# A graph-attention kernel: the 32-partition loads issued from two queues

### What does this kernel compute?

```python
Xp = einsum('bnf,fo->bno', x, W_a)
A = einsum('bno,bmo->bnm', Xp, Xp)
mag = norm(A, axis=2, keepdims=True)
A = A / (mag * swapaxes(mag, 1, 2))
e = where(A >= 0, A, -0.2 * A)
att = softmax(where(adj > 0, e, -9e15), axis=2)
x = layernorm(x + elu(einsum('bnm,bmf->bnf', att, x) + bias))
out = layernorm(x + einsum('bnm,bmo->bno', adj, x @ weight) + bias1)
```

### What was edited?

Each of the loads by 32 partitions (adj_quad, x_nat, x_rep) is issued for the lower two groups by SyncE and for the upper two by ScalarE, and each half has a semaphore of its own. On ScalarE the loads of adj_quad stand behind the leaky slope of the step after the one that freed the buffer, those of x_rep in steps 2 to 4 and those of x_nat in step 5; at the start ScalarE waits for its half of the first x and then issues eight loads ahead of its first copy. The upper half of the very last adj_quad stays with SyncE. adj_nat, the weights and the stores are issued as before.

```diff
@@ helpers, now for either queue
-        def load_x(eng, j, groups):
+        def load_x(eng, j, groups, landed):
 
             for q in groups:
-                eng.dma_start(x_nat[q * S:(q + 1) * S, j % RING, :, 0:F], rows(x, j, q, 0, T)).then_inc(x_in[j % RING], 16)
+                eng.dma_start(x_nat[q * S:(q + 1) * S, j % RING, :, 0:F], rows(x, j, q, 0, T)).then_inc(landed[j % RING], 16)
+
+        def load_rep(eng, j, s, groups, landed):
+
+            for a in groups:
+                eng.dma_start(x_rep[a * S:(a + 1) * S, s, :, 0:F], rows(x, j, (a + s + 1) % Q, 0, T)).then_inc(landed[s], 16)
...
+        def load_quad(eng, m, groups, landed):
+
+
+            if m >= QUAD:
+
+                eng.wait_ge(adjt_ready, m - QUAD + 1)
+            j, c = m // T, m % T
+            first = c % HT * QN + c // HT * P
+            for q in groups:
+                eng.dma_start(adj_quad[q * S:(q + 1) * S, m % QUAD],
+                              adj[j, first:first + P, q * QN:(q + 1) * QN]
+                              .rearrange("(b r) k -> r b k", r=S)).then_inc(landed[m % QUAD], 16)
@@ SyncE
-            load_x(sp, 0, (0, 2))
-
-            sp.wait_ge(x_in[0], Q * 16)
+            load_x(sp, 0, (0, 1), x_in)
+
+            sp.wait_ge(x_in[0], 2 * 16)
             load_nat(0)
             load_nat(1)
-            load_x(sp, 1, range(Q))
+            load_x(sp, 1, (0, 1), x_in)
             load_nat(2)
             for n in range(Q - 1):
-                load_rep(0, n)
-            load_quad(0)
+                load_rep(sp, 0, n, (0, 1), rep_in)
+            load_quad(sp, 0, (0, 1), quad_lower_in)
...
                         sp.wait_ge(h_part, (j - 1) * 2 * Q + Q + i + 1)
-                        load_rep(j, i - 1)
+                        load_rep(sp, j, i - 1, (0, 1), rep_in)
...
                         if m + QUAD < B * T:
-
-                            sp.wait_ge(adjt_ready, m + 1)
-                            load_quad(m + QUAD)
+                            load_quad(sp, m + QUAD, (0, 1), quad_lower_in)
+                            if m + QUAD == B * T - 1:
+
+                                load_quad(sp, m + QUAD, (2, 3), quad_upper_in)
...
-                        load_x(sp, j + 2, range(Q))
+                        load_x(sp, j + 2, (0, 1), x_in)
@@ TensorE (x_nat; x_rep alike)
-                pe.wait_ge(x_in[j % RING], (j // RING + 1) * Q * 16)
+                pe.wait_ge(x_in[j % RING], (j // RING + 1) * 2 * 16)
+                pe.wait_ge(x_upper_in[j % RING], (j // RING + 1) * 2 * 16)
@@ ScalarE
+            def upper_quads(k):
+
+                if k in (1, 2, 3):
+                    load_quad(act, k - 1, (2, 3), quad_upper_in)
+                for m in turns[k - 1] if k > 0 else ():
+                    if m + QUAD < B * T - 1:
+                        load_quad(act, m + QUAD, (2, 3), quad_upper_in)
+
             act.dma_start(wa_sb[:], w_a).then_inc(wa_in, 16)
-            load_x(act, 0, (1, 3))
+            load_x(act, 0, (2, 3), x_upper_in)
+
+            act.wait_ge(x_upper_in[0], 2 * 16)
+            load_x(act, 1, (2, 3), x_upper_in)
+            for n in range(Q - 1):
+                load_rep(act, 0, n, (2, 3), rep_upper_in)
 
             take_xT(0, 0)
...
+                if i == 4:
+                    load_x(act, 2, (2, 3), x_upper_in)
                 leaky(0, i)
+                upper_quads(i)
                 if i > 0:
                     exp_of_scores(0, i - 1)
...
                     leaky(j, i)
+                    upper_quads(j * T + i)
+                    if i in (2, 3, 4):
+
+                        act.wait_ge(h_part, (j - 1) * 2 * Q + Q + i)
+                        load_rep(act, j, i - 2, (2, 3), rep_upper_in)
+                    if i == 5 and j + 2 < B:
+
+                        act.wait_ge(x_used, j * 2)
+                        load_x(act, j + 2, (2, 3), x_upper_in)
@@ VectorE, transpose_adj
-                dve.wait_ge(quad_in[m % QUAD], (m // QUAD + 1) * Q * 16)
+                dve.wait_ge(quad_lower_in[m % QUAD], (m // QUAD + 1) * 2 * 16)
+                dve.wait_ge(quad_upper_in[m % QUAD], (m // QUAD + 1) * 2 * 16)
```

More of the change, by code:

```diff
@@ L157, in gnn_kernel @@
         nat_in = [sem(f"nat_in{r}") for r in range(NAT)]
-        quad_in = [sem(f"quad_in{r}") for r in range(QUAD)]
+        quad_lower_in = [sem(f"quad_lower_in{r}") for r in range(QUAD)]
+        quad_upper_in = [sem(f"quad_upper_in{r}") for r in range(QUAD)]
         x_in = [sem(f"x_in{r}") for r in range(RING)]
+        x_upper_in = [sem(f"x_upper_in{r}") for r in range(RING)]
         rep_in = [sem(f"rep_in{g}") for g in range(Q - 1)]
+        rep_upper_in = [sem(f"rep_upper_in{g}") for g in range(Q - 1)]
         out_done = [sem(f"out_done{g}") for g in range(2)]
@@ L214, in load_nat @@
                 sp.dma_start(adj_nat[:, k % NAT], adj[j, first_row(t):first_row(t) + P, :]).then_inc(nat_in[k % NAT], 16)
[L216 to L229, removed]
             def store_out(j, half):
@@ L264, in _ @@
                     if k in (2, 3):
-                        load_quad(k - 1)
+                        load_quad(sp, k - 1, (0, 1), quad_lower_in)
                     for m in turns[k] if k < B * T else ():
                         if m + QUAD < B * T:
-                            sp.wait_ge(adjt_ready, m + 1)
-                            load_quad(m + QUAD)
+                            load_quad(sp, m + QUAD, (0, 1), quad_lower_in)
+                            if m + QUAD == B * T - 1:
+                                load_quad(sp, m + QUAD, (2, 3), quad_upper_in)
                     if i == 4 and j + 2 < B:
@@ L393, in attend @@
                     if half == 0 and s > 0 and t == 0:
-                        pe.wait_ge(rep_in[s - 1], (j + 1) * Q * 16)
+                        pe.wait_ge(rep_in[s - 1], (j + 1) * 2 * 16)
+                        pe.wait_ge(rep_upper_in[s - 1], (j + 1) * 2 * 16)
                     for a in range(Q):
```

### Where does the old version spend its time?

The page is one execution under the profiler, slowest core; times in us unless marked ns, Lnnn a source line. Parts: engine busy times, 40 slices in busy tenths (PEclk is TensorE's granted clock), DMA queues, the critical chain, the costliest instruction groups (busy, mean ns, idle before and its releaser), DMA issues.

```text
span 455.1 us, 13560 instructions
## 1 busy us (share of the span) xinstructions
PE 412.3 (91%) x5585; PEld 324.7 (71%) x5585; DVE 382.1 (84%) x856; ACT 249.7 (55%) x410; POOL 104.1 (23%) x161
## 2 busy tenths in 40 slices
PE   8698898899989999799988999899999999979972
PEld 7587786867967697767966588776978577657631
DVE  1478899988899998998898988997899979988823
ACT  2285655664546664566547655476646645426242
POOL 0202011311014411260112510252112710132162
PEclk9798999999999999999999999999999999989987
DMA  6959269995897769996999969997698559951311
GB/s 191 233 190 248 90 170 243 248 252 158 222 245 210 213 177 263 239 239 177 239 233 220 204 178 263 254 231 180 198 249 219 187 152 223 244 128 48 95 46 46
DMA packets 90749, 89.24 MB, mean 196 GB/s; under 512 B 8256, under 2 KB 82496, under 8 KB 90688
## 3 DMA queue, kind: packets, MB, share of 16 engines
q1 hardware_dynamic: 89712, 87.92, 80.0%
q10 hardware_dynamic: 976, 0.46, 0.4%
HBM read 84.15 MB, written 4.19 MB: 194 GB/s over the span
## 4 chain that ended last, share of the span: by engine, by line
PE 57%; DVE 27%; ACT 6%; issue 6%; POOL 1%; DMA 1%; SPq 0%; DVEq 0%; POOLq 0%
PE h_ps L399 17%; PE bank_u L413 15%; DVE masked L784 6%; DVE p_t L794 6%; DVE adj_t L805 5%; PE s_ps L369 3%; PE s_ps L376 3%; PE s_ps L375 3%; ACT score L571 3%; PE s_ps L379 3%; PE bank_e L320 2%; DVE masked L778 2%; PE bank_e L350 2%; DVE h L846 2%; PE bank_e L413 2%
## 5 line engine op out<-in xcount | busy, mean ns | idle before, releaser
L575 ACT ACTIVATE masked<-masked,neg_max 128x1024 f32<-128x1024 f32 x64 | 73.6, 1150 | 80.5 <-DVE neg_max L784 80.5
L399 PE MATMUL h_ps<-x_rep,p_t 32*128 32x129 f32 x3072 | 100.6, 276 | 7.2 <-issue 7.2
L413 PE MATMUL bank_u<-adj_t,x 128*128 128x512 f32 x224 | 102.1, 603 | 3.7 <-ACT x L598 3.4
L784 DVE CUSTOM_DVE_ANT_0 masked<-score,masked 128x1024 f32<-128x1024 f32 x64 | 80.0, 1250 | 29.2 <-ACT score L571 28.6
L399 PEld LDWEIGHTS h_ps<-x_rep,p_t 32*128 32x128 f32 x3072 | 92.4, 188 | 16.9 <-issue 15.5
L571 ACT ACTIVATE score<-s_ps 128x1024 f32<-128x1024 f32 x64 | 65.4, 1022 | 56.9 <-PE s_ps L379 44.0
L805 DVE STREAM_TRANSPOSE adj_t<-adj_quad 128x1024 f32<-128x1024 f32 x64 | 78.1, 1228 | 1.9 <-DMA adj_quad<-in_adj_dram 1.7
L794 DVE STREAM_TRANSPOSE p_t<-masked 128x1024 f32<-128x1024 f32 x64 | 77.7, 1214 | 0.6
L413 PEld LDWEIGHTS bank_u<-adj_t,x 128*128 128x128 f32 x224 | 41.7, 194 | 49.2 <-issue 44.4
L712 POOL TENSOR_SCALAR var_eps<-mv 128x4 f32<-128x4 f32 x32 | 9.5, 297 | 210.3 <-DVE mv L835 210.0
L778 DVE TENSOR_SCALAR masked<-adj_nat 128x1024 f32<-128x1024 f32 x64 | 44.0, 688 | 7.1 <-DMA adj_nat<-in_adj_dram 2.4
(11 more groups left out here) (100 smaller groups left out, 516.6 us busy)
## 6 DMA issues: line engine op xcount, KB each, us to landing
adj_nat<-in_adj_dram SPq DMA_DIRECT2D x64, 512.0 KB, 6.7
adj_quad<-in_adj_dram SPq DMA_DIRECT2D x256, 128.0 KB, 4.2
x_rep<-in_x_dram SPq DMA_DIRECT2D x96, 128.0 KB, 4.8
x_nat<-in_x_dram SPq DMA_DIRECT2D x30, 128.0 KB, 5.0
out_dram<-z SPq DMA_DIRECT2D x56, 64.0 KB, 1.8
out_dram<-x1b SPq DMA_DIRECT2D x6, 64.0 KB, 1.7
x_nat<-in_x_dram ACTq DMA_DIRECT2D x2, 128.0 KB, 3.2
b_sb<-in_L_gnn_bias_dram SPq DMA_DIRECT2D x2, 64.0 KB, 5.7
```

The lines of the kernel that those rows point to most:

```text
L399: mm = pe.matmul(h_ps[:, a, 0:F + 1], p_t[group, half, (a + s) % Q * T + t, :], rows_x, start=(c == 0), stop=(c == C - 1))
L413: mm = pe.matmul(dst[:], x1[:, m, :], adj_t[:, (j * 2 + half) % RING, m, :], start=(m == 0), stop=(m == T - 1))
L575: nc.scalar.activation(masked[:, i % 2], masked[:, i % 2], ACT.Exp, scale=-1.0, bias=neg_max[:, j % 2, i:i + 1]).then_inc(exp_ready, 1)
L784: nc.vector.tensor_tensor_reduce(masked[:, i % 2], score[:, kept(i)], masked[:, i % 2], -1.0, TOP, ALU.add, ALU.min, neg_max[:, j % 2, i:i ...
```

### What were the times without the change?

| | |
|---|---|
| median of three runs | 454.54 us |
| the profiled execution, its own time | 456.91 us |
| its span in the profile | 455.1 us |
| TensorE (PE) busy | 412.3 us, 91% |
| VectorE (DVE) busy | 382.1 us, 84% |
| ScalarE (ACT) busy | 249.7 us, 55% |
| GpSimd (POOL) busy | 104.1 us, 23% |
| DMA engines, packets of SyncE's queue (q1) | 80.0% of 16 engines |
| DMA engines, packets of ScalarE's queue (q10) | 0.4% of 16 engines |
| mean granted TensorE clock | 0.976 of full speed |

### What was predicted before the run?

The prediction took TensorE (91% busy) and VectorE (84%) to bound the kernel, the loads hardly. It summed 454.5 + 3.8 (start) + 4 (ScalarE's issues) - 2 (load waits) = 460.3 us, 8 times in 10 between 453 and 469 us.

### What happened to the run time?

Slower: a run takes 2.6% more time than it did.

The kernel after the change takes 468.6 us, the median of four runs (463.44 to 473.8), beside 454.63 us before; the ratio is 1.0258 with a 95% interval of 1.020 to 1.0317, so the change costs 2.6%, some 12 us. Ratios and intervals here leave out disturbed, longer runs, so they are not always those of the medians. The profiled executions span 468.4 and 455.1 us; by their own times, 470.41 and 456.91 us, each is some 2 us over its kernel's median.

The account below looks back on a forecast made before the run.

Parts of the forecast that it names:

- the direction: Whole kernel: slower by over 0.3%, chance 0.73; within 0.3% had 0.10, faster by over 0.3% had 0.17.
- the sum: Whole kernel: 454.5 + 3.8 (start) + 4 (issues in the steps) - 2 (shorter load waits) = 460.3 us.
- the loads hardly bind the kernel: Steady state: VectorE's waits ending on adjacency loads sum to 2.4 + 1.7 us, so two queues give back 4 us at most.
- The start: Before ScalarE's first copy: eight issues now come first, making everything up to the first scores 3.8 us later.
- ScalarE's eight issues and the table load: At the start: issues take 3.8 us, to 8.7 us; the 1.28 us table load slides behind them, to 10.0 us.
- ScalarE's issues in the steps: Steps 2 to 5: issues not hidden in ScalarE's waits cost 0.6 us per batch, about 4 us over seven batches.
- The gain of some 2 us: VectorE's waits for adjacency loads: two queues give back 4 us at most, counted as 2 us.

### Why the direction was right and the size too small

The measured time is 468.6 us, 2.6% over before; the forecast was slower, 460.3 us with a range to 469. The direction held, but the sum was less than half of the loss. The step that failed is the one that the loads hardly bind the kernel, so that a second queue can only give time back: the sum had no cost for the moved loads themselves. They are the main cause beside the start: with only the upper halves of the adjacency issued by ScalarE the kernel took 2.19% longer, about 10 us, where tiny loads issued by ScalarE in place of all that moved in the steps cost 0.47%.

**The start was mis-sized: 3.8 us forecast, 5.3 us measured.** That ScalarE's eight issues and the table load would stand ahead of its first copy was right: the copy moved from 6.22 to 10.50 us, 4.3 us. Six of the issues took 3.16 us, 0.53 each, where 0.48 was taken. What was left out is TensorE's clock: it stood still for 4.74 us and then ran at 1.2 instead of 2.4 GHz, so that its first 16 projections took 3.78 instead of 2.05 us. With the start alone put back to SyncE the first scores came within 0.4 us of where they were before.

**ScalarE's issues in the steps: about 4 us forecast, about 2 us measured, and 4 not excluded.** With tiny loads issued at the same places on the kernel before, which cost ScalarE's queue the same time and move next to nothing, the kernel took 0.47% longer (-0.1% to 1.0%), 2.1 us by the middle and up to 4.7. In its trace VectorE's waits for ScalarE's activation ahead of h and for the exponential were 5.3 us, where they had been 1.4 us. Part of the loss lies between slopes 0 and 1 (1.3 us over seven batches with the tiny loads, 1.7 us with the change).

**The gain of some 2 us is not to be seen in the time.** VectorE's waits for the adjacency did shrink: that for adj_nat, 2.4 us before, is no longer among the waits, and that for adj_quad went from 1.7 to 2.3 us, 1.8 us less in sum. But the median loads landed no sooner (adj_nat 7.2 us after, 6.7 before), and TensorE now waited 0.8 us for the rotated copies. The Trainium skill, "DMA: Bandwidth & Descriptors", section "Issuing engines are not separate DMA queues", says that loads of all issuers run on the same 16 DMA engines and that a second issuer saves only issuing time. The traces agree: 196 GB/s over the span before, 191 after.

**The missing term: the moved loads, and TensorE without code.** The prediction asked only which engine waits for a load. TensorE's code, as it is read here, also comes over the DMA engines, in packets of 16 KB. In the attention behind slope 5 it uses this code up fast (81 matmuls, each with a weight load, in 2.52 us before the change), and the DMA engines are full there (with the adjacency alone their busy share was 1.07 during a stop). Already before the change TensorE stood still in that attention for 7.2 us over the run in waits put down to "issue"; this row was on the page and was not read. After the change these gaps are 9.9 us, the waits for the rotated copies another 0.8 us, and in two batches the clock falls behind the gap, so that the matmuls themselves take 2.5 us more; the stretch between the leaky slopes of steps 5 and 6 grows by 6.8 us in the two traces.

What is shown: with the adjacency's upper halves alone on ScalarE's queue, and x and its copies left with SyncE, the kernel takes 2.19% longer (1.35% to 3.04%), about 10 us, and 7.6 of the 8.8 us by which its trace is longer lie in that stretch; with every real load issued as before and only tiny loads added on ScalarE, 0.47%. Most of the cost is thus the moved loads, not their issuing. A late packet of code goes with a stop: in batch 3 it started 0.9 us ahead of slope 5 before, 0.3 us behind it after the change and 1.9 us behind it with the adjacency alone, and TensorE stood still for 1.05, 2.24 and 3.86 us; in the last of these it then ran 5 us at half its clock.

What is not shown is that the second queue makes the code late throughout. In batches 4 and 7 the packet came earlier and the stops were no longer than before (2.07 and 2.56 us before, 2.06 and 1.51 us after). And with the start put back to SyncE, or the rotated copies, the gaps were 7.2 and 7.3 us, as before the change, and yet these kernels took 1.88% and 2.72% longer; in the second of them the start, still ScalarE's, is worth only some 5 of about 12 us.

Two other causes fell as the main one: that the copies of x come a step later (with them put back to SyncE alone the ratio was still 1.0272), and that the added waits move the ends of TensorE's blocks of code (with one semaphore for both halves the gaps moved, the ratio was 1.035). The parts don't add up: with the adjacency put back to SyncE and x still split, the kernel was the slowest of all, 1.0483. It would fit that the use of the second queue costs, whichever loads it carries, more than their number; no run isolates that.

**What stays open** is why the packet comes later where it does. The Trainium skill, "DMA: Bandwidth & Descriptors", section "Queues, rings and completion order", says that each DMA engine serves the queues that have work in turn, packet by packet; a second full queue would then take turns ahead of the code's. The later packets of batches 1 and 3 agree with that, but a deeper backlog, because two engines issue at once, would look the same, and so would the other time at which ScalarE issues its halves, behind the leaky slope of a later step; no run here tells these apart. Nor is every us of the stretch told by the gaps. The runs of one kernel spread by several us (449 to 462 us for the one before), and the stretch differed by 4.7 us between two profiles of kernels that are alike in the steps, so that the share of each load is known only to some us.

### What carries over to other kernels?

With the DMA engines near full, moving loads to a second issuing engine gave no bandwidth here and cost more than the issuing, and an engine's own code is among what shares the DMA engines. Before such a change, look for idle time of a busy engine that is put down to "issue" in the middle of a run of like instructions, and hold it against the packets of the instruction queues. Issues placed ahead of the first instruction of the chain at the start were paid in full (4.3 us), and the clock that fell meanwhile came on top.

### What was not expected of the hardware?

TensorE restarted about 3 us (2.4 to 3.1) behind the start of a packet of code in all 38 stops of 0.6 us and more in this attention that nothing else released, whichever kernel. A gap of 2 to 4 us in TensorE's work was followed in several batches by the lower of its two clocks: in the worst, 87 matmuls with 32 rows took 5.11 us, where 81 took 2.52 us at full clock. ScalarE's issue of a load of 256 bytes in all held its queue as long, 0.43 us, as one of 128 KB.
